# Expert attention: the gate bias moved into a matmul's weights, the mix over experts moved to GpSimd, and the tail's small steps placed anew

**Profile.** The page is one execution under the profiler, slowest core; times in us unless marked ns, Lnnn a source line. Parts: engine busy times, 40 slices in busy tenths (PEclk is TensorE's granted clock), DMA queues, the critical chain, the costliest instruction groups (busy, mean ns, idle before and its releaser), DMA issues.

```text
span 3968.2 us, 65994 instructions
## 1 busy us (share of the span) xinstructions
PE 3508.8 (88%) x25468; PEld 1892.0 (48%) x25468; DVE 2600.4 (66%) x4041; ACT 2000.5 (50%) x2844; POOL 1285.1 (32%) x1924
## 2 busy tenths in 40 slices
PE   8877788885999997599999999999999999999994
PEld 5367444433555554344444444444444444444442
DVE  0156355544555443588888888888888888888882
ACT  0033344441333332266666666666666666666662
POOL 0023211101111111224444544445444454444545
PEclk9955699995999997699999999999999999999996
DMA  6300000000000000222212221222221222222210
GB/s 246 136 0 0 1 0 0 0 0 0 1 0 0 0 0 8 41 41 42 42 34 41 44 44 35 38 44 41 44 39 35 42 44 41 39 39 41 42 31 6
DMA packets 64239, 131.28 MB, mean 33 GB/s; under 512 B 38233, under 2 KB 38361, under 8 KB 61913
## 3 DMA queue, kind: packets, MB, share of 16 engines
q1 hardware_dynamic: 63979, 127.73, 14.8%
HBM read 38.48 MB, written 4.19 MB: 11 GB/s over the span
## 4 chain that ended last, share of the span: by engine, by line
PE 37%; DVE 12%; ACT 6%; issue 4%; POOL 1%; SPq 0%; DMA 0%; POOLq 0%; DVEq 0%
PE exp_ps_o L1662 11%; PE exp_ring L1646 9%; DVE exp_neg_max L1956 7%; PE exp_ring L1623 6%; ACT exp_probs L1840 5%; PE exp_ps_m L1693 3%; PE exp_ring L1635 2%; PE exp_ps_m L1749 1%; PE exp_ps_m L1715 1%; PE exp_ps_m L1677 1%; DVE exp_oT L1981 1%; PE exp_ps_m L1710 1%; DVE exp_q_lo L1993 1%; ACT exp_fT L1875 1%; PE exp_ps_m L1725 1%
## 5 line engine op out<-in xcount | busy, mean ns | idle before, releaser
L1956 DVE TENSOR_REDUCE exp_neg_max<-exp_ring 128x2 f32<-128x1024 f32 (+3 forms) x1536 | 1448.8, 953 | 299.4 <-PE exp_ring L1635 194.5
L1840 ACT ACTIVATE exp_probs<-exp_ring 128x1024 f32<-128x1024 f32 (+3 forms) x1536 | 1226.2, 809 | 663.2 <-PE exp_ring L1646 654.6
L2193 POOL TENSOR_SCALAR_AFFINE_SELECT exp_probs<-exp_probs 128x256 f32<-128x256 f32 x1024 | 417.7, 409 | 1217.3 <-ACT exp_probs L1840 1212.3
L1646 PE MATMUL exp_ring<-exp_q,exp_k 64*128 64x512 f32 (+3 forms) x3072 | 717.7, 444 | 50.0 <-DVE exp_neg_max L1956 43.2
L1623 PE MATMUL exp_ring<-exp_k,exp_q 63*128 63x512 f32 (+3 forms) x3072 | 605.0, 379 | 98.8 <-ACT exp_probs L1840 74.1
L1662 PE MATMUL exp_ps_o<-exp_probs,exp_v 128*32 128x512 f32 (+3 forms) x6144 | 667.0, 506 | 3.8 <-POOL exp_probs L2193 3.0
L1646 PEld LDWEIGHTS exp_ring<-exp_q,exp_k 64*128 64x128 f32 x3072 | 305.9, 185 | 637.9 <-DVE exp_neg_max L1956 308.1
L1623 PEld LDWEIGHTS exp_ring<-exp_k,exp_q 63*128 63x128 f32 x3072 | 307.2, 189 | 201.7 <-ACT exp_probs L1840 126.2
L1635 PE MATMUL exp_ring<-exp_masks 64*128 64x128 bf16 x4096 | 309.1, 224 | 0.0
L1198 DVE TENSOR_REDUCE att_neg_max<-att_ps_s 128x1 f32<-128x1024 f32 x128 | 156.4, 1222 | 139.1 <-PE att_ps_s L1036 138.2
L1060 PE MATMUL att_ps_o<-att_probs,att_v 128*65 128x512 f32 x512 | 237.8, 592 | 0.0
(11 more groups left out here) (302 smaller groups left out, 5027.9 us busy)
## 6 DMA issues: line engine op xcount, KB each, us to landing
tok_x<-x SPq DMA_DIRECT2D x16, 2176.0 KB, 8.4
exp_q<-exp_q_hi SPq DMA_DIRECT2D x512, 64.0 KB, 2.4
exp_k<-exp_k_hi SPq DMA_DIRECT2D x128, 128.0 KB, 2.4
exp_q<-exp_q_lo SPq DMA_DIRECT2D x256, 64.0 KB, 2.3
exp_k<-exp_k_lo SPq DMA_DIRECT2D x128, 64.0 KB, 2.4
exp_live<-exp_sees SPq DMA_DIRECT2D x256, 32.0 KB, 2.0
exp_q<-exp_m_rows SPq DMA_DIRECT2D x256, 4.0 KB
out<-exp_o SPq DMA_DIRECT2D x16, 256.0 KB, 2.7
```

Source lines behind the costliest of these rows:

```text
L1646: last = nc.tensor.matmul(slot[:, e, 0:w], k_in[n][64 * e:64 * e + 64, P * kb:P * kb + P], q_in[n][j][64 * e:64 * e + 64, q0:q0 + w], star ...
L1840: nc.scalar.activation(probs[:, step % 3, 2 * j:2 * j + 2, 0:w], ring[(2 * p) % 3][:, :, 0:w], ACT.Exp, scale=float(DH) ** 0.5).then_inc(s ...
L1956: nc.vector.tensor_reduce(neg_max[:, c, 2 * j:2 * j + 2, qb], ring[(2 * p + 1) % 3][:, :, 0:w], axis=AX_X, op=ALU.max, negate=True).then_i ...
L2193: nc.gpsimd.affine_select(block, block, pattern=[[0, 2], [1, P]], base=0, channel_multiplier=-1, compare_op=ALU.is_ge, fill=zero).then_inc ...
```

**Timings so far.**

| | before |
|---|---|
| median of 3 runs | 3977.55 us (3974.02 to 3980.45) |
| profiled execution: time, span | 3969.85 us, 3968.2 us |
| TensorE (PE) busy | 3508.8 us, 88% |
| VectorE (DVE) busy | 2600.4 us, 66% |
| ScalarE (ACT) busy | 2000.5 us, 50% |
| GpSimd (POOL) busy | 1285.1 us, 32% |
| chain that ended last | PE 37%, DVE 12%, ACT 6%, issue 4%, POOL 1% |

**Computes.**

```python
scores = einsum('bnesd,bntd->bnest', q, k) * d ** 0.5 + causal
qkv = einsum('bnest,bntd->bnesd', softmax(scores), v)
qkv = where(pad[:, :, None], 0.0, qkv)
out = transpose(qkv, (0, 1, 3, 2, 4)).reshape(b, nh, s, ne * d)
gs = softmax(einsum('bnsf,nef->bnse', out, gate_w) + gate_b[None, :, None, :])   # the gate, over experts
mixed = einsum('bnsed,bnse->bnsd', out.reshape(b, nh, s, ne, d), gs)             # the mix over experts
hn = layernorm(mixed + resid, ln_g, ln_b)
fx = transpose(hn, (0, 2, 1, 3)).reshape(b, s, h).reshape(b, s, nh, d)           # from here on: the tail
pm = fx == 0
hx = relu(where(pm, 0.0, fx @ fc1_w.T + fc1_b))
hx = where(pm, 0.0, hx @ fc2_w.T + fc2_b)
hx = layernorm(hx + fx, fnorm_g, fnorm_b)
fg = softmax(hx.reshape(b, s, h) @ fgate_w.T)
```

**Patch.** The gate's bias goes into the gate's weights: the row of `oT` that holds the first expert's sum of exponentials is multiplied by the bias, and the later product with the inverse sum leaves the bias; VectorE's addition of the bias is gone and the gate's steps are numbered anew. The sum over the four experts moves from one reduction on VectorE to two additions on GpSimd. In the tail, the masking of the hidden features (`live_hidden`) is cut into two halves, and the second matmul (`f2`) into three portions; a few small items lie at other steps.

```diff
-    [("gate", 128, NH * 84), ("gate_b", 128, NH * NE),
+    [("gate", 128, NH * 84),
...
-               (2, 3): ("fxT", 0), (2, 7): ("f1", 0), (2, 9): ("f1", 1), (2, 13): ("f2", 0), (2, 15): ("q", 2),
+               (2, 3): ("fxT", 0), (2, 7): ("f1", 0), (2, 8): ("f1", 1), (2, 12): ("f2", 0), (2, 13): ("f2", 1),
+               (2, 14): ("f2", 2), (2, 16): ("q", 2),
...
-GATE_AT = (12, 13, 14, 15, 18, 19)
+GATE_AT = (12, 13, 14, 18, 19)
...
+HIDDEN_AT = ((2, 8), (2, 10))
+F2_TILES = ((0, 1, 2, 3), (4, 5), (6, 7))
...
                 elif kind == "f2":
-                    wait(pe, "f1_live", b + 1)
-                    for t in range(NT):
+                    wait(pe, "f1_live", 2 * b + (1 if j == 0 else 2))
+                    for t in F2_TILES[j]:
                         last = nc.tensor.matmul(ps_m[:, D * t:D * t + D], hx[:, P * t:P * t + P], tw.fw("fc2"),
                                                 start=True, stop=True)
-                    last.then_inc(s["f2_mm"], 1)
+                    if j == 2:
+                        last.then_inc(s["f2_mm"], 1)
...
                 elif k == 1:
                     wait(dve, "g_sum", g + 1)
-                    bias = tw.fw("gate_b", lo=NE * n, n=NE).unsqueeze(1).to_broadcast([P, NT, NE])
-                    nc.vector.tensor_tensor(lg[:, 0], lg[:, 0], bias, ALU.add).then_inc(s["g_bias"], 1)
-                elif k == 2:
-                    wait(dve, "g_bias", g + 1)
                     nc.vector.reduce_max(gz[:, 0, :], lg[:, 0], axis=AX_X).then_inc(s["g_max"], 1)
...
-            def gate_mix(g, n, b):
-
-                wait(dve, "g_w", g + 1)
-                if n == 0:
-                    wait(dve, "n_cent", 2 * b - 1)
-                nc.vector.reduce_sum(mix[:, :, n, :], weighed[:, :, :, :].rearrange("p t e f -> p t f e"),
-                                     axis=AX_X).then_inc(s["g_mix"], 1)
...
-            def live_hidden(b):
-                wait(dve, "f1_sb", 2 * b + 2)
-                nc.vector.scalar_tensor_tensor(hx[0:64, :], fT[:, :], 0.0, hx[0:64, :], ALU.not_equal,
+            def live_hidden(b, j):
+                wait(dve, "f1_sb", 2 * b + j + 1)
+                part = hx[0:64, 512 * j:512 * j + 512]
+                nc.vector.scalar_tensor_tensor(part, fT[:, 512 * j:512 * j + 512], 0.0, part, ALU.not_equal,
                                                ALU.mult).then_inc(s["f1_live"], 1)
...
+            def gate_pairs(g):
+
+                wait(pool, "g_w", g + 1)
+                nc.gpsimd.tensor_tensor(weighed[:, :, 0:2, :], weighed[:, :, 0:2, :], weighed[:, :, 2:4, :], ALU.add
+                                        ).then_inc(s["g_two"], 1)
+
+            def gate_mix(g, n, b):
+
+                wait(pool, "g_two", g + 1)
+                if n == 0:
+                    wait(pool, "n_cent", 2 * b - 1)
+                nc.gpsimd.tensor_tensor(mix[:, :, n, :], weighed[:, :, 0, :], weighed[:, :, 1, :], ALU.add
+                                        ).then_inc(s["g_mix"], 1)
...
                             elif p == 20:
                                 gate_weights(g - 1, (n - 1) % NH)
+                            elif p == 21:
+                                gate_pairs(g - 1)
+                            elif p == 22:
+                                gate_mix(g - 1, (n - 1) % NH, b)
                             elif p == 23:
                                 gate_residual(g - 1, (n - 1) % NH)
...
+            put("gate", np.asarray(x["L1_ffn_gate_b"][n, e]).reshape(1, 1), lo=84 * n + 68 + NE * e, row=DH)
```

More of the change, by code:

```diff
@@ L1496, in causal_heads @@
              "q_in0 q_in1 k_in0 k_in1 live0 live1 m_in0 m_in1 k_one k_zero q_zero stored consts_v "
-             "g_inv g_mul g_sum g_bias g_max g_sub g_exp g_z g_rz g_cf g_cfz g_w g_mix g_res "
+             "g_inv g_mul g_sum g_max g_sub g_exp g_z g_rz g_cf g_cfz g_w g_two g_mix g_res "
              "n_sum n_mean n_cent n_sq n_var n_eps n_root n_out n_g n_b f1_live y_add "
@@ L1534, in read @@
             wait(engine, "f1_sb", 2 * (b - 1) + j + 1)
-        elif kind == "f2":
+        elif kind == "f2" and j == 2:
             wait(engine, "y_sb", b)
@@ L1825, in _ @@
             values(g, NH - 1, NSTEP - 1)
-            for item in [("r", 1), ("fxT", 0), ("f1", 0), ("f1", 1), ("f2", 0), ("foT", 0), ("fg", 0), ("fg", 1), ("fg", 2)]:
+            for item in [("r", 1), ("fxT", 0), ("f1", 0), ("f1", 1), ("f2", 0), ("f2", 1), ("f2", 2), ("foT", 0), ("fg", 0), ("fg", 1), ("fg", 2)]:
                 read(pe, *prev)
@@ L2017, in gate_step @@
                     wait(dve, "g_sum", g + 1)
-                    bias = tw.fw("gate_b", lo=NE * n, n=NE).unsqueeze(1).to_broadcast([P, NT, NE])
-                    nc.vector.tensor_tensor(lg[:, 0], lg[:, 0], bias, ALU.add).then_inc(s["g_bias"], 1)
+                    nc.vector.reduce_max(gz[:, 0, :], lg[:, 0], axis=AX_X).then_inc(s["g_max"], 1)
                 elif k == 2:
-                    wait(dve, "g_bias", g + 1)
-                    nc.vector.reduce_max(gz[:, 0, :], lg[:, 0], axis=AX_X).then_inc(s["g_max"], 1)
-                elif k == 3:
                     wait(dve, "g_max", g + 1)
@@ L2026, in gate_step @@
                                             ).then_inc(s["g_sub"], 1)
-                elif k == 4:
+                elif k == 3:
                     wait(dve, "g_exp", g + 1)
@@ L2136, in body @@
                                 gate_step(g - 1, (n - 1) % NH, GATE_AT.index(p))
-                            elif p == 22:
-                                gate_mix(g - 1, (n - 1) % NH, b)
                         if n == 0 and not last:
@@ L2148, in body @@
                                 norm_step(mixed, 2 * (b - 1), MIXED_AT.index((n, p)))
-                            elif (n, p) == (2, 11):
-                                live_hidden(b - 1)
+                            elif (n, p) in HIDDEN_AT:
+                                live_hidden(b - 1, HIDDEN_AT.index((n, p)))
                             elif (n, p) in OUT_AT:
@@ L2168, in _ @@
                 gate_step(g, NH - 1, k)
-            gate_mix(g, NH - 1, b)
             wait(dve, "g_res", NH * B)
@@ L2172, in _ @@
                 norm_step(mixed, 2 * b, k)
-            live_hidden(b)
+            live_hidden(b, 0)
+            live_hidden(b, 1)
             live_out(b)
@@ L2368, in _ @@
             gate_weights(g, NH - 1)
+            gate_pairs(g)
+            gate_mix(g, NH - 1, B - 1)
             gate_residual(g, NH - 1)
@@ L2473, in pack @@
             put(name, np.broadcast_to(np.asarray(x["L1_ffn_" + w]), (P, DH)), lo=DH * n)
-    put("gate_b", np.broadcast_to(np.asarray(x["L1_ffn_gate_b"]).reshape(NH * NE), (P, NH * NE)))
     return packed
```

**Predicted.** The prediction took TensorE to bound the expert layer. About 14 us of relief from VectorE, nothing for GpSimd's additions, and 8 us for the query projection against a like gain gave 3963 us, range 3935 to 3984.

**After the run.** Change in run time: +1.1%.

The changed kernel took 4018.62 us (median of 4 runs, 4010.42 to 4022.14) against 3975.78 us for the kernel before (4 runs beside them): the ratio is 1.0112, with a 95% interval of 1.0079 to 1.0145. It is slower by 43 us, where 15 us less had been forecast.

The account below looks back on a forecast made before the run.

Parts of the forecast that it names:

- the query projection stood at 8 us: Third query projection, one step instead of two ahead of the gate's rows: may cost half a microsecond an image, 8 us.
- a like gain from the portions: Tail's second matmul, same columns spread over portions: the shorter burst gains about what the query projection may cost, 8 us.
- The 14 us that the work taken from VectorE was to bring: Expert layer's 64 heads: a sixth to a fifth of VectorE's removed 79 us returns as time, about 14 us.
- some 26 us in 400: Expert layer: TensorE is busy 374 of every 400 us; only its remaining idle time can be won.
- the 79 us taken from VectorE: In each of 64 heads VectorE loses the mix reduction, 1.02 us, and the bias addition, 0.22 us: together 79 us.
- the 43 us that TensorE idles before key tiles: Whole kernel: key tiles sat idle 43 us for VectorE's row maxima, taken as the most the relief could reach.
- GpSimd's additions cost nothing: Two additions a head, some 65 us in all, cost nothing: GpSimd is under half busy, its masks due steps later.
- the prediction's case for a slower kernel: Closer small items and delayed masks, about 1.5 us an image each way, give about 3988 us; slower by over 0.2%: 0.14.
- the two pairs of small items that move closer together: In the slower case, two closer pairs of small items make TensorE wait for the shared bank, about 1.5 us an image.
- the delayed masks: In the slower case, the fuller GpSimd delays its masks, about 1.5 us an image.

**Why the prediction was wrong.**

The main cause: the tail's small items were put at steps where TensorE then waits, once an image, and this costs 2.52 us in the third head of an image, 38 us in 15 images, of the 43 us by which the kernel became slower. With these steps alone put into the kernel before, it took 4025.21 us beside 3994.23 (1.0074, interval 1.0052 to 1.0096); with everything else of the change and the old steps, 3993.73 beside 3994.23 (1.0003, interval 0.9994 to 1.0013). The step of the prediction that failed is its price for these items: the earlier half of the first matmul had no term in the sum, and the query projection stood at 8 us against a like gain from the portions, so that all of it came to nothing. The 14 us that the work taken from VectorE was to bring did not come either. The rest of the 43 us, and what the lower clock of TensorE adds in a run, was not separated; the lengths of the heads leave the clock out, and the two medians with the steps alone are 31 us apart and not 38.

**That TensorE bounds the layer, and idles some 26 us in 400.** This held, and it is why each new wait of TensorE shows in the time.

**That the 79 us taken from VectorE bring about 14 us.** They bring nothing (1.0003 above). The prediction took a share of the removed time by VectorE's part in the chain and by the 43 us that TensorE idles before key tiles. Neither says that a mix or a bias stands in front of such a wait, and hardly any does. By the count in the program, key tile p waits for the maxima of query tile p-2 (the description ahead of the prediction says p-1). The first key tile that a mix can hold back is thus that of step 1 in the next head, and for a bias that of step 16; in the trace before, none of the 43.2 us stands at these two steps. At step 2 of the third heads 2.2 us stood and went with the change, and there the query tiles then waited 2.4 us more for their exponential. The key tiles of steps 23 and, in the next head, 0 and 1 show the slack behind a mix. Timeline of the kernel before (start us, length us, engine, line, operation):

```profile
3421.93 0.50 PE L1646 MATMUL exp_ring<-exp_q,exp_k 64*128 64x512 f32 x2
...
3422.59 1.03 DVE L2039 TENSOR_REDUCE exp_mix<-exp_weighed 128x128 f32<-128x512 f32 x1
...
3423.28 0.49 PE L1646 MATMUL exp_ring<-exp_q,exp_k 64*128 64x512 f32 x2
3423.53 0.95 DVE L1956 TENSOR_REDUCE exp_neg_max<-exp_ring 128x2 f32<-128x768 f32 x1
...
3425.19 0.50 PE L1646 MATMUL exp_ring<-exp_q,exp_k 64*128 64x512 f32 x2
```

And the same steps after, without the mix on VectorE:

```profile
3450.80 2.00 DVE L1960 TENSOR_REDUCE exp_neg_max<-exp_ring 128x2 f32<-128x768 f32 x2
...
3451.01 0.50 PE L1649 MATMUL exp_ring<-exp_q,exp_k 64*128 64x512 f32 x2
...
3451.51 0.45 POOL L2219 TENSOR_TENSOR exp_mix<-exp_weighed 128x128 f32<-128x128 f32 x1
...
3452.34 0.49 PE L1649 MATMUL exp_ring<-exp_q,exp_k 64*128 64x512 f32 x2
...
3454.27 0.50 PE L1649 MATMUL exp_ring<-exp_q,exp_k 64*128 64x512 f32 x2
```

Before, the mix holds the next maximum, that of query tile 23, back by most of a microsecond, and the key tiles start 3.26 us apart over two steps (3421.93 to 3425.19). After, the maximum starts at once, and the key tiles are 3.26 us apart again (3451.01 to 3454.27): the maximum was due later than the mix made it. The Trainium skill, Perfetto Trace Analysis, section Optimizing Scalar/DVE Operations, says that moving operations between GpSimd and VectorE might not help, since they share a port. The time agrees that it did not help, but these rows show another reason: slack.

**That GpSimd's additions cost nothing.** This held. They take 1.18 us a head, a little more than the 1.02 us estimated, and GpSimd stays half idle. Nor did they delay the masks, as the prediction's case for a slower kernel had it: TensorE's products of probabilities and values waited 3.0 us for them in the layer before and 1.8 us after.

**That the first matmul's earlier half costs nothing.** It had no term in the sum; the prediction had the two pairs of small items that move closer together only in its case for a slower kernel, with 3988 us. Put alone, with the masking in halves, into the kernel that has bias and mix as changed and the tail's old steps, the half at step 8 costs 1.23 us an image (4012.69 us in one run, beside 3994.23 for the kernel before). Timeline of the changed kernel (ScalarE, then TensorE's first matmul of the tail, its ReLU on ScalarE, the next exponentials, the query tile):

```profile
3465.15 1.00 ACT L1844 ACTIVATE exp_probs<-exp_ring 128x1024 f32<-128x1024 f32 x1
...
3465.70 0.69 PE L1713 MATMUL exp_ps_m<-exp_fT,f 64*128 64x512 f32 x1
...
3466.23 0.59 PE L1713 MATMUL exp_ps_m<-exp_fT,f 64*128 64x512 f32 x1
...
3466.86 0.68 ACT L1885 ACTIVATE exp_hx<-exp_ps_m,f 64x512 f32<-64x512 f32 x1 [0.70 <-PE exp_ps_m L1713]
...
3467.44 1.27 ACT L1844 ACTIVATE exp_probs<-exp_ring 128x1024 f32<-128x1024 f32 x2
...
3468.50 0.44 PE L1626 MATMUL exp_ring<-exp_k,exp_q 63*128 63x384 f32 x2 [1.16 <-ACT exp_probs L1844]
```

Step 8 is an even one, which already has the product of probabilities and values; the added matmul puts off key tile 9's exponential, and the ReLU is ahead of it in ScalarE's order (3466.86, then 3467.44). Query tile 10 waits for that exponential, and TensorE stands for 1.16 us. In all, the query tiles of step 10 in the third heads waited 0.7 us for exponentials before and 18.0 us after, most of the growth from 74.1 to 101.4 us. Before, the half was at step 9, which has no such product. That these waits have less slack than those of the key tiles lies in the order of the program: both reach back three score tiles, as there are three buffers, but between a query tile and the key tile that needs its maxima lie the values and small items of two steps, and between a key tile and the query tile that needs its exponential those of one.

**That the query projection costs half a microsecond an image, against a like gain from the portions.** Both terms were off. Put alone into the same kernel, the projection at step 16 costs 1.21 us an image (4006.81 us in one run, beside 3994.23). Timeline of the changed kernel (values, projection, high part on ScalarE, low part on VectorE, the gate's rows):

```profile
3477.31 1.07 PE L1665 MATMUL exp_ps_o<-exp_probs,exp_v 128*32 128x512 f32 x8
...
3478.31 0.73 PE L1680 MATMUL exp_ps_m<-exp_xs,exp_wx 128*128 128x512 f32 x2
...
3479.07 0.69 ACT L1857 ACTIVATE exp_q_hi<-exp_ps_m,exp_wb 128x512 fp32r<-128x512 f32 x1 [1.33 <-PE exp_ps_m L1680]
...
3479.80 0.75 DVE L1997 SCALAR_TENSOR_TENSOR exp_q_lo<-exp_ps_m,exp_wb,exp_q_hi 128x512 fp32r<-128x512 f32 x1 [1.14 <-ACT exp_q_hi L1857]
...
3480.60 1.12 PE L1696 MATMUL exp_ps_m<-f,exp_oT 128*128 128x84 f32 x8 [0.89 <-DVE exp_q_lo L1997]
```

In the even step 16 the projection stands behind 1.07 us of values, its bank is free again only when VectorE has read it, and the gate's rows at step 17 wait 0.89 us for that. Before, a whole step lay between. The groups of TensorE after (gate's rows, second matmul) put this wait at 12.2 us in all, 0.8 us in each of 15 images; what makes up the rest of the 1.21 us was not followed:

```profile
L1696 PE MATMUL exp_ps_m<-f,exp_oT 128*128 128x84 f32 x1024 | 146.4, 287 | 13.1 <-DVE exp_q_lo L1997 12.2 <-DVE exp_oT L1985 0.9
...
L1718 PE MATMUL exp_ps_m<-f,exp_hx 65*128 65x64 f32 x256 | 41.8, 302 | 0.8 <-ACT exp_hx L1885 0.8
```

The portions gained nothing either. Before, the second matmul ran in one piece, and after, in three (timelines of the kernel before and then of the changed one):

```profile
3442.64 1.97 PE L1715 MATMUL exp_ps_m<-f,exp_hx 65*128 65x64 f32 x16 [0.26 <-DVE exp_hx L2060]
```

```profile
3471.81 1.10 PE L1718 MATMUL exp_ps_m<-f,exp_hx 65*128 65x64 f32 x8
...
3473.51 0.66 PE L1718 MATMUL exp_ps_m<-f,exp_hx 65*128 65x64 f32 x4
...
3475.21 0.66 PE L1718 MATMUL exp_ps_m<-f,exp_hx 65*128 65x64 f32 x4
```

That is 2.42 us in place of 1.97 for the same columns, 0.45 us more; put alone into the same kernel, the portions made the third head 0.46 us longer. The one run with them took 3998.39 us beside 3966.29, 32 us more; it has slow copies on VectorE (told of below) in 9 heads and 51 us more at TensorE's lower clock than the trace of before, and whether the portions bring those on is open. The three parts come to 2.90 us when each is alone and to 2.52 us together.

So the case for a slower kernel named a mechanism that came, the two closer pairs of items, but gave it some 10 us over before and a chance of 0.14. If its 1.5 us an image is meant for each of its two causes, they make 48 us in 16 images and, on top of 3963 us, about 4011 us; 3988 us has room for one of them. The pairs cost 1.23 and 1.21 us an image, in 15 images 37 us, and the other cause, the delayed masks, nothing; and of the first pair it is ScalarE's order that holds TensorE, not the shared bank.

**What to carry to other kernels.**

Where engines work in step, ask of each wait how far it reaches back, and what lies between. The busy time of an engine and its share of the chain do not price work taken from it: here 79 us from VectorE brought nothing, since next to none of the waits for its maxima stood behind that work. Work put ahead of a result that is due soon is paid for: here one small matmul and its ReLU, one step earlier, cost 1.23 us an image. Before a small item is moved, list what its new step already holds on every engine that it passes, and who frees its buffer for the next item.

**What the runs showed of the hardware that was not expected.**

A copy of 16 columns on VectorE takes 0.17 us or 1.09 us, by how long before it an operation of GpSimd began. Here are the same two operations in the kernel before, and then in a kernel with bias and mix as changed and the tail's steps as before, there with the key tile that then waited (timelines):

```profile
3476.21 1.13 POOL L2248 TENSOR_TENSOR exp_y<-exp_y,f 128x512 f32<-128x512 f32 x1
3476.22 0.17 DVE L1967 CAST exp_m_cols<-exp_neg_max 128x16 fp32r<-128x16 f32 x1
```

```profile
2485.10 1.09 POOL L2250 TENSOR_TENSOR exp_y<-exp_y,f 128x512 f32<-128x512 f32 x1
2485.13 1.09 DVE L1970 CAST exp_m_cols<-exp_neg_max 128x16 fp32r<-128x16 f32 x1
...
2487.60 0.39 PE L1648 MATMUL exp_ring<-exp_q,exp_k 64*128 64x256 f32 x2 [0.81 <-DVE exp_neg_max L1959]
```

In the second the copy ends 0.03 us after GpSimd's operation does, and the wait of 0.81 us makes the fourth head 0.9 us longer. The gap between the two starts differs by about 0.02 us. In all eight traces of this case the 112 fourth heads of the images 3 to 16 divide there: the copy was short in the 39 in which GpSimd's operation began up to 15 ns before it, and long in the 73 in which it began 16 to 32 ns before. It was long in 1 and 2 of 16 fourth heads in two traces of the kernel before, in 5 after the change, in 9 with the second matmul's portions, and in 14 in each of the four kernels on another chip, one of which keeps bias and mix on VectorE; so it is not the moved work that brings it. Whether the kernel before meets it there as often was not traced. The Trainium skill, SBUF — State Buffer, section Who interferes with whom, says that a copy on VectorE may need the ports that it shares with GpSimd, and that the later of the two then blocks until the first is done; the second trace agrees, with 1.09 us. The first trace does not show it: there the copy ran at once, beside an operation that had begun 0.01 us earlier. GpSimd's operation is the longer one there (1.13 us against 1.09; over the eight traces 1.12 to 1.14 against 1.09), so it may be the one that waited; no row shows that.

TensorE fell to its lower level, 1.2 GHz (0.5 in the records of the granted clock), for short stretches. Two neighbouring images of one kernel, that with the moved work and the old steps (windows; columns: stretch, length, busy us and count of PE, PEld, DVE, ACT and POOL, granted clock, DMA share, GB/s):

```profile
2361.96:2503.06 141.10, 131.10 (x1204) 66.30 (x1204) 115.08 (x168) 91.37 (x134) 70.51 (x117) 1.00 0.23 41
2503.06:2648.70 145.64, 135.64 (x1204) 67.99 (x1204) 115.49 (x169) 91.43 (x134) 70.48 (x117) 0.96 0.22 40
```

The same work takes 141.10 us at a granted clock of 1.00 and 145.64 us at 0.96, with 10.2 us at the lower level: 4.5 us. In the records of the granted clock, from the first exponential of the expert layer to the last, TensorE spent 72.5 us at the lower level before and 120.3 us after. Which of TensorE's waits bring it on was not tried.
